# Layer 1 of a macaron block on Trainium2: shared jobs begun beside the expert choice

### What does this kernel compute?

```python
def moe(x):                        # Wr: 128x8, 8 experts, top 2, hidden size 512
    shared = gelu(x @ Wfc_s + bfc_s) @ Wproj_s + bproj_s
    probs = softmax(x @ Wr)
    topk_p, topk_i = top_k(probs, 2)
    topk_p = topk_p / topk_p.sum(-1, keepdims=True)
    routed = sum(expert_e(x) * gate[:, e:e + 1] for e in range(8))   # gate is 0 where e was not chosen
    return shared + routed

x = x + 0.5 * moe(layernorm(x))
x = x + retention(layernorm(x))
x = x + 0.5 * moe(layernorm(x))
```

### What was edited?

- The shared jobs of layer 1 are begun before the choice of the first half; the last tile of the head is scored after the first job has been turned.
- In the head VectorE normalises the even tiles and ScalarE the odd ones. A gelu on one column is put at the head of ScalarE's program, and the load of the constants is queued behind the first half of x.
- VectorE takes 14 steps of the first half's choice after splitting job 0, and 15, 8 and 8 steps beside jobs 0, 1 and 2.
- The second half's row statistics move from the head to jobs 3 to 5, and its scale is worked out in two parts, between scatters 4 and 20 of the first half.
- The second half's turning, scoring and choice are placed four to five jobs later, the splitting of the weights two jobs earlier.

```diff
-TURN_AT, SPLIT_AT = (1, 1), 4
-COUNT_AT, PLACE_AT = (12, 5), (14, 6)
-ROUTING_STEPS = ({10: 7, 11: 7, 13: 1, 15: 12, 16: 12, 17: 12}, {3: 6, 4: 8, 5: 1, 6: 17, 7: 19})
+TURN_AT, SPLIT_AT = (6, 1), 2
+COUNT_AT, PLACE_AT = (16, 5), (18, 6)
+ROUTING_STEPS = ({14: 7, 15: 7, 17: 1, 19: 12, 20: 12, 21: 12}, {3: 6, 4: 8, 5: 1, 6: 17, 7: 19})
+FIRST_STEPS = {0: 15, 1: 8, 2: 8}
+EARLY_STATS, EARLY_SHIFT = {3: (9, 10, 11), 4: (12, 13), 5: (14, 15)}, {4: 0, 7: 1}
+RESTORE_FROM, EARLY_AFTER = 5, (4, 20)
+EARLY = HALF // 2
...
 def sync_load(sp):
-        sync_const(sp)
...
         sp.dma_start(x[:, 2 * SUB:HALF, :], m["x_dram"][:, 2 * SUB:HALF, :]).then_inc(loaded_x[1], 16)
+        sync_const(sp)
...
 def tensor_route(pe):
...
-        score_rows(pe, 0, HALF_TILES - 1)
-        count_rows(pe, 0)
-        total_rows(pe, 0)
-        place_rows(pe, 0)
+    def tensor_first(pe, i):
+        if i == 0:
+            count_rows(pe, 0)
+        if i == 1:
+            total_rows(pe, 0)
+            place_rows(pe, 0)
...
 def tensor_jobs(pe, layer):
         turn(mine[0])
+        if layer == 0:
+            score_rows(pe, 0, HALF_TILES - 1)
         for i, job in enumerate(mine):
             up(job)
             if i + 1 < len(mine):
                 turn(mine[i + 1])
+            if layer == 0:
+                tensor_first(pe, i)
...
 def scalar_route(act):
-        act.wait_ge(loaded_small, 48)
+        act.wait_ge(preset, 2)
+        act.activation(gelu_ready[:], eps[:, 0:1], ACT.Gelu_apprx_tanh)
         for t in range(HALF_TILES):
-            take_turned(act, 0, t)
-            if t == 3:
+            if t % 2:
+                act.wait_ge(head_shift, t // 2 + 1)
+                for j in range(SUB):
+                    act.activation(xn_rows(SUB * t + j), x[:, SUB * t + j, :], ACT.Identity, bias=shifted[1][:, j:j + 1],
+                                   scale=rstd[1][:, j:j + 1]).then_inc(xn_head[1], 1)
+            if t:
+                take_turned(act, 0, t - 1)
+            if t == 5:
                 round_weights(act, 0)
...
-    def vector_between(dve, layer, i, routing):
+    def vector_between(dve, layer, i, routing, first):
+        if layer == 0:
+            for _ in range(FIRST_STEPS.get(i, 0)):
+                next(first, None)
+            for t in EARLY_STATS.get(i, ()):
+                early_row_stats(dve, t)
+            if i in EARLY_SHIFT:
+                early_shift_rows(dve, EARLY_SHIFT[i])
...
 def vector_route(dve):
-        for t in range(HALF_TILES):
+        for t in range(0, HALF_TILES, 2):
             row_stats(dve, 0, t)
-            if t:
-                normalise(dve, t - 1)
-            if t == 5:
-                early_row_stats(dve, HALF_TILES)
+            row_stats(dve, 0, t + 1)
+            normalise(dve, t)
+            head_shift_rows(dve, t + 1)
+            if t == 4:
                 split_weights(dve, 0)
-        normalise(dve, HALF_TILES - 1)
-        for t in range(HALF_TILES + 1, TILES - 2):
-            early_row_stats(dve, t)
-        for step, _ in enumerate(choose_and_place(dve, 0)):
-            if step == ROUTE:
-                for t in range(TILES - 2, TILES):
-                    early_row_stats(dve, t)
...
 def vector_jobs(dve, layer, meanwhile):
         split_x(mine[0])
         if layer == 0:
-            early_shift_rows(dve)
+            early_row_stats(dve, HALF_TILES)
+            for _ in range(ROUTE + 1):
+                next(first)
...
 def pool_route(pool):
         for t in range(HALF_TILES):
             row_scale(pool, 0, t)
-        rows = rstd_late[:, HALF:]
-        pool.wait_ge(early_stats, STATS * HALF_TILES)
-        pool.tensor_tensor(rows, mv_late[:, HALF:, 1], eps[:, 0:1].to_broadcast([P, HALF]), ALU.add).then_inc(early_var, 1)
-        pool.wait_ge(early_var, 1)
-        pool.tensor_tensor(rows, rows, half_neg[:, 0:1].to_broadcast([P, HALF]), ALU.pow).then_inc(early_rstd, 1)
+        done = 0
+        for part, after in enumerate(EARLY_AFTER):
+            scatter_rows(pool, 0, range(done, after))
+            early_scale(pool, part)      # the two operations above, on half the columns
+            done = after
+        scatter_rows(pool, 0, range(done, COLUMNS[0]))
+        pool_gaps(pool, 0)
```

More of the change, by code:

```diff
@@ L128, in ffn_programs @@
     keep, pb, sem = m["keep"], m["bank"], m["sem"]
+    gelu_ready = keep("gelu_ready", [P, 1])
     stats = [keep(f"stats{i}", [P, SUB, 6]) for i in range(2)]
@@ L201, in ffn_programs @@
     stats_step, var_eps, rstd_done, xn_done = sem("stats_step"), sem("var_eps"), sem("rstd_done"), sem("xn_done")
+    xn_head, head_shift = [sem(f"xn_head{i}") for i in range(2)], sem("head_shift")
     xn_turned, xf_done, logits_done = sem("xn_turned"), sem("xf_done"), sem("logits_done")
@@ L234, in wait_for_rows @@
     def wait_for_rows(engine, layer, t):
[L236 to L239, removed]
+        if t < HALF_TILES:
+            if layer == 0:
+                engine.wait_ge(xn_head[t % 2], SUB * (t // 2 + 1))
+            else:
+                engine.wait_ge(late_xn, SUB * (t + 1))
         else:
-            engine.wait_ge(xn_done, SUB * (TILES + RESTORED.index(t) + 1))
+            engine.wait_ge(xn_done, SUB * (t - HALF_TILES + 1 if layer == 0 else HALF_TILES + RESTORED.index(t) + 1))
     def banks_of(q):
@@ L608, in scalar_between @@
     def scalar_between(act, layer, i):
-        t = RESTORED[i] if layer == 1 and i < len(RESTORED) else BESIDE[0] + i if layer == 0 else TILES
-        if HALF_TILES <= t < BESIDE[layer] if layer else t < TILES:
-            act.wait_ge(shift_late if layer else early_shift, 1)
+        t = RESTORED[i] if layer == 1 and i < len(RESTORED) else HALF_TILES + i - RESTORE_FROM if layer == 0 else TILES
+        if HALF_TILES <= t < (BESIDE[1] if layer else TILES):
+            if layer:
+                act.wait_ge(shift_late, 1)
+            else:
+                act.wait_ge(early_shift, (SUB * t - HALF) // EARLY + 1)
             restore_rows(act, t)
-        elif t < TILES:
+        elif layer == 1 and t < TILES:
             act.wait_ge(shift_done, t - BESIDE[1] + 1)
@@ L688, in scalar_jobs @@
         take_x(mine[0])
+        if layer == 0:
+            take_turned(act, 0, HALF_TILES - 1)
         for i, job in enumerate(mine):
@@ L714, in vector_preset @@
         dve.memset(y_rows[:], 0.0).then_inc(preset, 2)
-        dve.wait_ge(loaded_small, 48)
     def area(q, at, size):
@@ L763, in early_row_stats, with early_shift_rows, head_shift_rows @@
             dve.bn_aggr(mv_late[:, SUB * t + j, :], taken[:, j, :]).then_inc(early_stats, 1)
-    def early_shift_rows(dve):
-        dve.wait_ge(early_rstd, 1)
-        dve.scalar_tensor_tensor(shifted_late[:], mv_late[:, HALF:, 0], -1.0, rstd_late[:, HALF:], ALU.mult, ALU.mult).then_inc(early_shift, 1)
+    def early_shift_rows(dve, part):
+        dve.wait_ge(early_rstd, part + 1)
+        at, rows = slice(EARLY * part, EARLY * (part + 1)), slice(HALF + EARLY * part, HALF + EARLY * (part + 1))
+        dve.scalar_tensor_tensor(shifted_late[:, at], mv_late[:, rows, 0], -1.0, rstd_late[:, rows], ALU.mult, ALU.mult)\
+           .then_inc(early_shift, 1)
+    def head_shift_rows(dve, t):
+        dve.wait_ge(rstd_done, t + 1)
+        if t >= 2:
+            dve.wait_ge(xn_head[1], SUB * (t // 2))
+        dve.scalar_tensor_tensor(shifted[1][:], mv[1][:, :, 0], -1.0, rstd[1][:], ALU.mult, ALU.mult).then_inc(head_shift, 1)
     def shift_rows(dve, layer, t):
@@ L1010, in normalise @@
         for j in range(SUB):
-            dve.tensor_scalar(xn_rows(SUB * t + j), x[:, SUB * t + j, :], mv[t % 2][:, j, 0:1], rstd[t % 2][:, j:j + 1],
-                              ALU.subtract, ALU.mult).then_inc(xn_done, 1)
+            dve.tensor_scalar(xn_rows(SUB * t + j), x[:, SUB * t + j, :], mv[0][:, j, 0:1], rstd[0][:, j:j + 1],
+                              ALU.subtract, ALU.mult).then_inc(xn_head[0], 1)
     def vector_gates(dve, q):
@@ L1060, in update @@
             counted_here["updates"] += 1
-        mine, routing = of_layer[layer], choose_and_place(dve, 2 * layer + 1)
+        mine, routing, first = of_layer[layer], choose_and_place(dve, 2 * layer + 1), choose_and_place(dve, 0)
         split_x(mine[0])
         if layer == 0:
-            early_shift_rows(dve)
+            early_row_stats(dve, HALF_TILES)
+            for _ in range(ROUTE + 1):
+                next(first)
         if layer == 1:
@@ L1074, in vector_jobs @@
             split_h(job, 1)
-            vector_between(dve, layer, i, routing)
+            vector_between(dve, layer, i, routing, first)
             meanwhile(i)
@@ L1090, in row_scale @@
         if at >= 2:
-            pool.wait_ge(xn_done, SUB * (at - 1))
+            pool.wait_ge(xn_head[t % 2], SUB * min(at // 2, HALF_TILES // 2))
         pool.tensor_tensor(rstd[t % 2][:], veps[:], half_neg[:], ALU.pow).then_inc(rstd_done, 1)
@@ L1097, in pool_route, with early_scale @@
             row_scale(pool, 0, t)
```

(21 more changed lines are left out.)

### What did one profiled run look like?

The page is one execution under the profiler, slowest core; times in us unless marked ns, Lnnn a source line. Parts: engine busy times, 40 slices in busy tenths (PEclk is TensorE's granted clock), DMA queues, the critical chain, the costliest instruction groups (busy, mean ns, idle before and its releaser), DMA issues.

```text
span 1425.1 us, 31337 instructions
## 1 busy us (share of the span) xinstructions
PE 1290.1 (91%) x10776; PEld 1021.5 (72%) x10776; DVE 1103.0 (77%) x2382; ACT 1014.0 (71%) x1894; POOL 786.8 (55%) x854
## 2 busy tenths in 40 slices
PE   5599889999999399999999999899799999999993
PEld 5487678878877266777777766677587888788882
DVE  7767876666878489889988898977478666788996
ACT  1386568888888177777777766687488888888661
POOL 2577218862566245555633322488724880678586
PEclk9999999999999589999999999999799999999997
DMA  9814347866766355545443433353236775677233
GB/s 282 234 47 163 113 129 209 234 189 179 216 201 175 114 165 167 166 135 160 153 148 131 146 126 123 119 182 98 68 105 183 209 229 171 195 211 216 67 79 79
DMA packets 206045, 225.06 MB, mean 158 GB/s; under 512 B 17856, under 2 KB 160576, under 8 KB 205888
## 3 DMA queue, kind: packets, MB, share of 16 engines
q1 hardware_dynamic: 147264, 168.51, 38.6%
q0 software_dynamic: 16384, 33.59, 7.9%
q10 hardware_dynamic: 42240, 20.98, 4.9%
HBM read 132.29 MB, written 90.72 MB: 156 GB/s over the span
## 4 chain that ended last, share of the span: by engine, by line
PE 34%; DVE 11%; issue 8%; ACT 6%; DMA 4%; POOL 3%; ACTq 1%; DVEq 0%; POOLq 0%; SPq 0%
PE psum L1349 5%; PE psum L1384 4%; PE psum L1369 4%; DVE ret_masked L1676 2%; DMA ring<-y_slots,slot 2%; PE psum L513 2%; PE psum L1424 2%; PE psum L532 2%; PE psum L534 2%; PE psum L533 2%; PE psum L515 2%; PE psum L514 2%; ACT ffn_h L656 2%; POOL x_slots L1125 1%; DVE ffn_h_hi L1048 1%
## 5 line engine op out<-in xcount | busy, mean ns | idle before, releaser
L1176 POOL DMA_INDIRECT ring<-y_slots,slot x176 | 194.8, 1107 | 162.4 <-DMA y_slots<-ffn_y_rows 92.0
L1050 DVE TENSOR_TENSOR ffn_h_lo<-ffn_h,ffn_h_hi 128x1024 fp32r<-128x1024 f32 x224 | 274.5, 1226 | 7.7
L656 ACT ACTIVATE ffn_h<-psum,ffn_w_up 128x512 f32<-128x512 f32 (+1 forms) x384 | 215.1, 617 | 13.1 <-PE psum L515 8.1
L1125 POOL DMA_INDIRECT x_slots<-ffn_xn_late,slot x120 | 150.1, 1250 | 133.3 <-DVE slot L946 97.3
L1040 DVE TENSOR_TENSOR ffn_x_lo<-psum,ffn_x_hi 128x512 fp32r<-128x512 f32 x112 | 77.3, 690 | 172.9 <-ACT ffn_x_hi L631 172.7
L1523 ACT ACTIVATE ret_absed<-ret_masked 128x1536 f32<-128x1536 f32 x128 | 189.9, 1484 | 1.5 <-PE psum L1384 0.4
L1517 ACT ACTIVATE ret_masked<-psum 128x256 f32<-128x256 f32 x256 | 98.6, 385 | 119.9 <-DVE ret_masked L1676 118.9
L1676 DVE TENSOR_TENSOR ret_masked<-psum,ret_mask 128x512 f32<-128x512 f32 x256 | 172.9, 675 | 9.0 <-PE psum L1349 8.9
L1125 POOL DMA_INDIRECT x_slots<-xn_early,slot x128 | 137.1, 1071 | 43.2 <-issue 35.9
L1048 DVE CAST ffn_h_hi<-ffn_h 128x1024 fp32r<-128x1024 f32 x224 | 155.7, 695 | 3.7 <-PE psum L534 3.5
L513 PE MATMUL psum<-ffn_x_hi,ffn_w_up 128*128 128x512 f32 (+1 forms) x384 | 140.3, 365 | 14.7 <-DVE ffn_x_lo L1040 11.7
(11 more groups left out here) (213 smaller groups left out, 3152.6 us busy)
## 6 DMA issues: line engine op xcount, KB each, us to landing
ffn_w_up<-up_rows SPq DMA_DIRECT2D x96, 514.0 KB, 4.3
qk_copies<-ret_parts SPq DMA_DIRECT2D x128, 256.0 KB
ret_qk<-qk_copies SPq DMA_DIRECT2D x32, 1024.0 KB
ffn_xj<-x_slots SPq DMA_DIRECT2D x80, 256.0 KB, 4.4
y_slots<-ffn_y_rows ACTq DMA_DIRECT2D x80, 256.0 KB
x_slots<-ffn_y_rows SPq DMA_DIRECT2D x42, 256.0 KB, 4.0
up_rows<-ffn_w_down SPq DMA_DIRECT2D x8, 512.0 KB, 4.4
out<-x SPq DMA_DIRECT2D x16, 256.0 KB, 2.4
```

Of the source, the lines that this page charges most:

```text
L656: last = act.activation(to[:, cols], up_ps[c % UP_RING][:, cols], ACT.Gelu_apprx_tanh, bias=added[:, c:c + 1])
L1050: dve.tensor_tensor(h_lo[s][:], buf[:], h_hi[s][:].bitcast(F32), ALU.subtract).then_inc(lo_done, 1)
L1125: pool.indirect_dma_start(m["x_slot_rows"][half], slots_of(q, k), share_rows(n) if q == 2 else xn_rows(n), None)\
L1176: pool.indirect_dma_start(row, None, m["y_slot_rows"][q % 2][0:SHARE_JOBS[q] * JOB, :], slots_of(q, at)).then_inc(landed, 16)
```

### How fast was the old version?

| | |
|---|---|
| median of 3 runs | 1429.28 us (1427.38 to 1430.87) |
| profiled execution: span from first to last instruction | 1425.1 us (a time of its own beside the span is not recorded for it) |
| TensorE busy (matmul) | 1290.1 us, 91% |
| VectorE busy | 1103.0 us, 77% |
| ScalarE busy | 1014.0 us, 71% |
| GpSimd busy | 786.8 us, 55% |
| mean granted TensorE clock | 0.970 |
| GpSimd scatters (line 1125) from `xn_early` | 128, 1071 ns mean, 137.1 us |

### Faster or slower?

The edit cost 0.86% of the run time.

| | before | changed |
|---|---|---|
| median of the runs | 1428.33 us (4 runs, 1426.49 to 1430.87) | 1438.88 us (4 runs, 1438.36 to 1439.87) |
| ratio to before | 1 | 1.0086, 95% interval 1.0066 to 1.0106 |
| span of the profiled execution | 1425.1 us | 1438.1 us (its time 1439.87 us) |
| TensorE busy | 1290.1 us | 1292.6 us |
| VectorE busy | 1103.0 us | 1099.8 us |

The account below looks back on a forecast made before the run. The prediction took TensorE's in-order jobs, waiting for GpSimd's scatters, as the bound: the second half's first job turns 13 us later and nothing gives it back, so 1429.3 + 13, about 1442 us, range 1429 to 1453 us.

Parts of the forecast that it names:

- The start, forecast to be 25 us sooner: Layer 1's first shared job begins roughly 25 us sooner, as the 18.7 us choice no longer stands ahead of it.
- The first half's slots, forecast for 65 us: First half's choice, in pieces spread over jobs 0 to 2, takes 65 us instead of 54, as VectorE also serves jobs.
- its scatters, forecast to end near 167 us: First half's scatters on GpSimd: 65 us plus 92.7 us of scatters and about 9 us between them, ending near 167 us.
- What stands between the scatters was put at 9 us: Two inserted powers and a wait between them, among the first half's scatters: about 9 us.
- the 7 us allotted to the last write and the load: From the first half's scatters' end near 167 us to the first routed turn near 174 us.
- its 6 us: First routed job turned near 174 us, 6 us sooner than the 180.14 us of the kernel before.
- The step that most of the earlier start is lost in front of these scatters: The 25 us gained at the front is mostly lost waiting for the first half's scatters; 6 us remain.
- The second half, forecast at 230, 329 and 334 us: Second half: choice ends about 230 us, scatters near 329 us, first job turned near 334 us, 13 us later.
- The step that carried the sum: Second half's choice ends with job 21, not 17: 235.5 us in the old trace, 6 us sooner, so about 230 us.
- The way named for the other side: Later gathers and combinations have slack to swallow the stall; about 1423 us. Chance of faster by over 0.2%: 0.12.

### Why was the prediction right, and what was off?

**The main cause.** The change is slower because the second half's choice ends with job 21 and not with job 17. TensorE takes the jobs in order, and the second half's first routed job can be loaded only when GpSimd has made 64 scatters, which took 98 to 100 us from the end of the choice. They started at 231.1 us and not at 208.7 us and ended at 329.2 us. TensorE, which had reached that job at 314.1 us, paused for 19.2 us (1.7 us in the kernel before). Before the change 13.4 us lay between the end of the scatters and the turn of that job; after it 4.1 us did, so that 9.3 us of the 21.7 us by which the scatters ended later cost nothing, and 12.4 us were lost. Put alone into the kernel before, the four jobs' delay of the choice cost 14.7 us (1440.2 us against 1425.5 us, ratio 1.0092). In the changed kernel, with the choice ended with job 17 and counted at job 14, the ratio to before went from 1.0086 to 0.9969, about 17 us. Where in the job list the counting stands matters too: ended with job 17 as well but counted at job 15, behind the pause for the first routed job, the changed kernel made TensorE wait another 5.5 us and stood at 1.0034.

**The start, forecast to be 25 us sooner: it was 19 us.** VectorE split the first shared job at 35.2 us and not at 54.1 us. That is the choice's 18.7 us, which no longer stands in front. The other 6 us of the forecast, for which it gives no working, did not come: the last tile of the head was turned at 30.97 us, where it had been at 30.85 us, though the normalising was divided. VectorE stood 3.2 us for the rounding of the first weights, which ScalarE did only after its own third odd tile, and ScalarE then stood 4.5 us for VectorE's shift of the last tile. This mis-sized term cost nothing in the sum, as the gain was lost further on.

**The first half's slots, forecast for 65 us, and its scatters, forecast to end near 167 us.** They were 67.6 us and 172.4 us, where the kernel before had 54.5 us and 146.8 us. Of the 5.7 us too much, 2.6 us are the later start. What stands between the scatters was put at 9 us and came to 9.7 us (a wait of 2.8 us and four operations of 0.2, 3.3, 0.4 and 2.9 us). The 64 scatters themselves were put at 92.7 us, counted from 54.1 us, when VectorE had worked out the slots; the first scatter stood at 54.5 us, so that they took 92.3 us, and after the change they took 95.1 us (104.8 us less those 9.7 us). Against this, the 7 us allotted to the last write and the load were 4.1 us, so that the first routed job was turned at 176.5 us (forecast 174), 3.7 us sooner than before and not 6. The step that most of the earlier start is lost in front of these scatters held: with 16 of them left out, in a kernel whose second half had no long pause (1.2 us), that turn moved by 10.0 us and the time by 9.8 us. But the place that the forecast compares with, 180.1 us in the kernel before, was not set by the scatters. They had ended at 146.8 us, and the load was issued at 174.6 us, behind the weights that VectorE had still to split. The change splits them two jobs earlier and begins the jobs sooner: their loads were issued at 148.3 us, and the queue waited for the scatters in their place. The forecast says nothing of this, and its 6 us are the difference of two unlike waits; that they came near is in part luck.

**The second half, forecast at 230, 329 and 334 us.** The scatters started at 231.1 us and ended at 329.2 us, and the turn came at 333.3 us. It was 12.4 us later than before, forecast 13. The step that carried the sum reads the end of the choice four jobs later from the old trace and shifts it by the gain at the first routed job. It held to 1 us: VectorE's low part at that place of the loop came at 230.7 us and not at 235.5 us, 4.8 us sooner where 6 were taken. The stall was not wholly new, as the kernel before had 1.7 us of it.

**Nothing gives it back.** The next turn was 13.9 us late, as the pause had also dropped the granted clock; the last step of the profiled runs was 13.0 us late. The medians differ by less, 10.6 us (9 to 15 us by the interval). The way named for the other side, slack enough in the gathers, is ruled out by the 14.7 us that the delay cost when it was put alone into the kernel before: the turn was 14.6 us late there, and the end no less.

The trace shows the clock that goes with the pause: the granted clock was 0.50 of full speed, the level of 1.2 GHz, from 320 to 336 us, with TensorE idle until 333.3 us, and 1.00, 2.4 GHz, from 338 us. The four transposes behind the pause took 1.12 us, and those of the next job, 8.1 us later, 0.60 us. The Trainium skill, "TensorE: Matmul & The Clock Gate", Part 1, says that an idle array falls to 1.2 GHz, half of its clock; the trace agrees.

Between the scatters and the load that waits for them, the last scatter was issued at 328.20 us and the load at 330.48 us, 2.3 us later. The Trainium skill, "DMA: Bandwidth & Descriptors", Anatomy of one DMA, puts a fixed cost of some 2.0 us on a transfer issued by GpSimd, mostly for the receipt of the write; the trace is in line with it.

### What carries over to other kernels?

When work is moved along an ordered list of jobs, look at what its end releases: here a chain of 64 scatters of 1.5 us each had 13 us between its end and the turn of the job that needs it, of which the landing and the load need 4 us, and four jobs' delay of its start, 22 us, overran the 9 us that were free. An earlier start is worth only what the next wait with a fixed length leaves of it, so move the start of that chain first. And an edit that takes a wait away can make another: put what one engine must wait for into a pause that it has anyway, and compare the trace at the next fixed point, not only the total.

### What did the runs show of the hardware?

The 64 scatters of the second half took nearly the same time in six kernels: 98.8, 98.1, 97.8, 99.9, 98.6 and 99.2 us in the kernel before, in the change, in the kernel before with its second choice four jobs later, and in the change with that choice ended with job 17, with job 19, and with job 17 but counted at job 14. Those of the first half took 92.3 us before and 95.1 us after the change; why they are shorter is not shown. Halving a GpSimd power operation did not halve its time: 32 columns took 5.4 us in one piece, 16 columns took 3.3 and 2.9 us, so that two parts cost about 0.8 us more (durations on GpSimd are rough; from the start of either part to the next instruction it was 3.1 us). The mean granted clock says little by itself: it was 0.962 in the fastest of these kernels and 0.970 in the kernel before, with 0.83 against 0.91 from 160 to 200 us, where the fastest had an 8.3 us wait for the counting.
